# Attention stage of a four-layer graph kernel: score tiles handled in pairs, and layer 1's beta term as diagonal matrices

**Trace summary.** One profiled execution on the slowest core, in us unless ns is written; L12 is line 12 of the kernel. 1 busy time (PEld: TensorE's weight loads), 2 busy tenths in 40 slices (PEclk: granted clock), 3 DMA queues, 4 the chain that ended last, 5 costly groups with the idle time before them and its releaser, 6 DMA issues.

```text
span 995.5 us, 19959 instructions
## 1 busy us (share of the span) xinstructions
PE 881.7 (89%) x6528; PEld 513.1 (52%) x6528; DVE 645.5 (65%) x1902; ACT 511.8 (51%) x1124; POOL 322.2 (32%) x380
## 2 busy tenths in 40 slices
PE   0188989889898989888999999999999999999992
PEld 0155656556565656555455554454445555545551
DVE  5987988798889888888334432333214766754666
ACT  4878786778777778655311220111105466535334
POOL 3664454545445454443211121000002222212221
PEclk9999999999999999999999999999999999999997
DMA  7979595859595958200000000000000000000100
GB/s 222 278 224 247 173 261 156 231 154 263 152 253 148 248 171 240 65 1 2 1 1 1 1 1 1 1 1 1 1 1 1 1 1 1 1 1 1 43 22 22
DMA packets 84787, 89.36 MB, mean 90 GB/s; under 512 B 71296, under 2 KB 76544, under 8 KB 76544
## 3 DMA queue, kind: packets, MB, share of 16 engines
q1 hardware_dynamic: 81088, 88.09, 31.0%
q10 hardware_dynamic: 3648, 0.61, 0.3%
HBM read 69.81 MB, written 2.10 MB: 72 GB/s over the span
## 4 chain that ended last, share of the span: by engine, by line
PE 45%; issue 20%; DVE 17%; POOL 12%; DVEq 3%; ACT 1%; DMA 1%; ACTq 0%; POOLq 0%; SPq 0%
PE ps_acc L1212 26%; POOL e_parts L333 10%; PE ps_acc L1154 7%; PE ps_s L1140 5%; PE ps_t L1212 3%; DVE e_parts L763 3%; DVE ps_s L757 2%; POOL hyp L361 2%; PE ps_s L1280 1%; DVE ez L687 1%; PE ps_s L1243 1%; PE ps_t L1268 1%; DMA x<-in_x 1%; PE ps_s L1277 1%; ACT e_parts L557 1%
## 5 line engine op out<-in xcount | busy, mean ns | idle before, releaser
L333 POOL CAST e_parts<-ez 128x512 f16<-128x512 f32 x256 | 190.4, 746 | 213.4 <-ACT ez L484 203.4
L1154 PE MATMUL ps_acc<-h_a,e_parts 128*128 128x129 f16 x3072 | 223.3, 222 | 38.4 <-DVE e_parts L763 23.0
L1154 PEld LDWEIGHTS ps_acc<-h_a,e_parts 128*128 128x128 f16 x3072 | 191.8, 98 | 124.6 <-DVE e_parts L763 61.9
L484 ACT ACTIVATE ez<-ps_s,scal 128x512 f32<-128x512 f32 x256 | 191.4, 771 | 68.5 <-DVE ps_s L757 68.4
L763 DVE TENSOR_TENSOR e_parts<-ez,e_parts 128x512 f16<-128x512 f32 x256 | 189.0, 739 | 46.3 <-POOL e_parts L333 46.3
L1140 PE MATMUL ps_s<-u_t 128*128 (+1 forms) x768 | 211.3, 385 | 7.2 <-ACT ez L484 6.8
L1212 PE MATMUL ps_acc<-adj_t,stage 128*128 128x512 fp8e4 x896 | 199.9, 379 | 0.0
L757 DVE TENSOR_TENSOR ps_s<-ps_s,adj_t 128x512 f32<-128x512 f32 x256 | 176.6, 690 | 9.7 <-PE ps_s L1140 7.7
L1212 PE MATMUL ps_acc<-adj_t,h_a 128*128 128x512 fp8e4 x768 | 169.3, 379 | 0.0
L438 ACT ACTIVATE bytes<-stage 128x1024 uint8<-128x1024 f32 x128 | 134.3, 1049 | 35.8 <-DMA stage<-in_adj 35.8
L1212 PEld LDWEIGHTS ps_acc<-adj_t,stage 128*128 128x128 f16 x896 | 86.8, 98 | 97.6
(11 more groups left out here) (159 smaller groups left out, 752.5 us busy)
## 6 DMA issues: line engine op xcount, KB each, us to landing
stage<-in_adj SPq DMA_DIRECT2D x64, 1024.0 KB, 5.5
x<-in_x SPq DMA_DIRECT2D x4, 512.0 KB, 9.9
out<-x SPq DMA_DIRECT2D x8, 256.0 KB, 2.2
adj_t<-bytes SPq DMA_TRANSPOSE x64, 3.2
kernel_sb<-in_L_gnn_kernel ACTq DMA_DIRECT2D x1, 64.0 KB, 6.6
w_sb<-in_L_gnn_W ACTq DMA_DIRECT2D x1, 64.0 KB, 7.4
embed_top<-in_L_gnn_embed ACTq DMA_DIRECT2D x1, 64.0 KB, 7.9
embed_top<-in_L_gnn_layer ACTq DMA_DIRECT2D x1, 64.0 KB, 6.7
```

The source lines that it names most:

```text
L333: g.tensor_copy(e_parts[:, HI, s % RING, :], ez[:, s % RING, :]).then_inc(ehi_done, 1)
L484: a.activation(ez[:, s % RING, :], ps_s[:, s % RING, :], ACT.Exp, scale=beta_s, bias=shift_c).then_inc(exp_done, 1)
L1154: last = t.matmul(att_acc[:, b, 0:D + 1], e_parts[:, re, s % RING, P * b:P * (b + 1)], h_a[:, s, rh, 0:D + 1], start=(s == 0 and n == 0 an ...
```

**Starting point.**

- time, median of three (lowest to highest): 1001.25 us (991.61 to 1002.87)
- profiled execution: time, span: 997.35 us, 995.5 us
- mean granted TensorE clock: 0.986 of full speed
- busy over the span: TensorE, VectorE, ScalarE, GpSimd: 89%, 65%, 51%, 32%
- 160 to 260 us (attention): TensorE, VectorE, ScalarE, GpSimd busy, DMA share: 88.86, 84.79, 77.13, 48.57 us, 0.75
- 540 to 640 us (layer 0 aggregates): TensorE, VectorE busy: 100.00, 37.35 us
- chain that ended last, over the whole span: TensorE 45%, issue 20%, VectorE 17%, GpSimd 12%
- 896 aggregate matmuls, 512 columns wide (line 1212, layers 0 and 2): 199.9 us busy

**Reference program.**

```python
# layer 0, h = relu(layernorm(x))
deg = clip(adj.sum(axis=1), 1.0); dis = deg ** -0.5
diffusion = (dis[:, None] * adj * dis[None, :]) @ h - h
sim = h @ h.T / (norms[:, None] * norms[None, :])
attn = softmax(beta * sim * adj, axis=1)
x = x + diffusion + sigmoid(alpha) * (attn @ h - h)
# layer 1, h = relu(layernorm(x))
inv_deg = 1.0 / (sum(adj, axis=1) + beta)
agg = adj @ h + beta[:, None] * h
x = x + inv_deg[:, None] * agg @ kernel + bias
```

**Change tried.** Scores go into three pairs of PSUM banks (the two of `ps_t` are added to the four of `ps_s`). One mask product and one exp take a pair of tiles, 1024 wide; the high and low parts stay 512 wide with four buffers. VectorE does the mask product of the next pair ahead of the two low parts of this one, and TensorE issues the scores of two tiles, then the products of two. The accumulators are first copied to SBUF, and the softmax division reads the copy. The first mask product waits for the transposes of half a chunk, where it waited for a whole one; ScalarE casts one quarter (128x1024) after every exp, twelve pairs ahead. All loops of the attention are written out. In layer 1 the turn of h and its product with the weights are gone; ScalarE and VectorE build the high and low parts of 128x128 diagonals of beta, and twelve matmuls to a chunk add beta times h to the aggregate.

```diff
-Z_AHEAD = 2
-EARLY = 2
-CAST_AT = [3 * m + r for m in range(HPC) for r in (1, 2)]
-HD_AT = [8 + 6 * m for m in range(4)]
+PAIRS = NP * NCH
+BANKS = 3
+CAST_AHEAD = 12
+SUM_AT = [7, 9, 11, 13]
+HD_AT = [8, 10, 12, 14]
+LOW_AT = [9, 11, 13, 15]
 FILL_AT = [27, 28, 29, 30]
...
-T_AFTER = ([w + 6 for w in W_0], (), [20, 25, 36, 41, 52, 57, 68, 73], ())
+T_AFTER = ((), (), [20, 25, 36, 41, 52, 57, 68, 73], ())
...
+        diag = u_t[:, :, :].rearrange("p r (k f) -> p r k f", f=D)
...
+        att_sb = sb("att_sb", [P, BC, D + 1])
...
+        score_banks = (ps_s[:, 0:2, :], ps_s[:, 2:4, :], ps_t[:, :, :])
...
-            def high_part(s, base):
-                pool.wait_ge(exp_done, base + s + RING + 1)
-                pool.wait_ge(e_used, base + s + 1)
-                g.tensor_copy(e_parts[:, HI, s % RING, :], ez[:, s % RING, :]
+            def high_part(g_s):
+                if g_s % 2 == 0:
+                    pool.wait_ge(exp_done, g_s // 2 + 1)
+                if g_s >= RING:
+                    pool.wait_ge(e_used, g_s - RING + 1)
+                g.tensor_copy(e_parts[:, HI, g_s % RING, :], ez[:, g_s % RING, :]
                               ).then_inc(ehi_done, 1)
-            def root_degree(i):
-                pool.wait_ge(pow_in, i + 1)
-                power(dis[:, ds(BC * i, BC)], neg_half).then_inc(pow_ok, 1)
-            for i in range(NCH - 1):
+            def root_degree(c):
+                pool.wait_ge(pow_in, c + 1)
+                power(dis[:, BC * c:BC * (c + 1)], neg_half).then_inc(pow_ok, 1)
+            for c in range(NCH):
                 for s in range(NB):
-                    high_part(s, NB * i)
-                    if s == 20:
-                        root_degree(i)
-            for s in range(NB):
-                high_part(s, NB * (NCH - 1))
-                if s == 6:
-                    root_degree(NCH - 1)
+                    high_part(NB * c + s)
+                    if s == (13 if c == NCH - 1 else 19):
+                        root_degree(c)
...
-            cast_half(0, 4)
             put_ut(0)
             put_ut(1)
-            cast_half(0, 5)
+            cast_half(4)
             put_ut(2)
             put_ut(3)
-            cast_half(0, 6)
+            cast_half(5)
             put_ut(4)
-            cast_half(0, 7)
             put_ut(5)
-            def exp_step(s, base):
-                act.wait_ge(z_done, base + s + 1)
-                act.wait_ge(elo_done, base + s + 1)
-                a.activation(ez[:, s % RING, :], ps_s[:, s % RING, :], ACT.Exp, scale=beta_s,
+            def exp_pair(p):
+                act.wait_ge(z_done, p + 1)
+                if p >= 2:
+                    act.wait_ge(elo_done, 2 * p - 2)
+                at = 2 * p % RING
+                a.activation(ez[:, at:at + 2, :], score_banks[p % BANKS], ACT.Exp, scale=beta_s,
                              bias=shift_c).then_inc(exp_done, 1)
             act.wait_ge(col_ok, 1)
-            with act.Fori(0, NCH - 1) as i:
-                for s in range(NB):
-                    exp_step(s, NB * i)
-                    if s in CAST_AT:
-                        m = CAST_AT.index(s)
-                        cast_quarter(i + 1, m // 2, m % 2)
...
-            for s in range(NB):
-                exp_step(s, NB * (NCH - 1))
-                if s in HD_AT:
-                    high_hd(HD_AT.index(s))
+            for p in range(PAIRS):
+                exp_pair(p)
+                if p + CAST_AHEAD < PAIRS:
+                    cast_quarter(p + CAST_AHEAD)
+                if p // NP == NCH - 1 and p % NP in HD_AT:
+                    high_hd(HD_AT.index(p % NP))
...
+            def diag_high(m):
+                for b in range(BC):
+                    k = ds(BC * m + b, 1)
+                    last = a.activation(diag[:, HI, k, :].rearrange("p a f -> p (a f)"), ident32,
+                                        ACT.Copy, scale=beta2[:, k])
+                last.then_inc(diag_hi, 1)
             def layer0_chunk(m, bank):
                 agg_evac(m, bank)
                 relu_chunk(m, m)
-                ht_evac(m)
+                diag_high(m)
...
-            def wait_turned(chunk):
-                for at in adj_turned:
-                    dve.wait_ge(at, 16 * HPC // 2 * (chunk + 1))
-            def z_step(s, base, col, chunk):
-                if s % NB == 0:
-                    wait_turned(chunk)
-                dve.wait_ge(s_done, base + s + 1)
-                k = s % NB
-                v.tensor_tensor(ps_s[:, s % RING, :], ps_s[:, s % RING, :],
-                                adj_u8[:, k // 2, col, k % 2], ALU.mult).then_inc(z_done, 1)
-            def low_part(s, base):
-                dve.wait_ge(ehi_done, base + s + 1)
-                v.tensor_tensor(e_parts[:, LO, s % RING, :], ez[:, s % RING, :],
-                                e_parts[:, HI, s % RING, :], ALU.subtract).then_inc(elo_done, 1)
-            def att_tail(i):
-                dve.wait_ge(e_used, NB * (i + 1) + RING)
-                v.reciprocal(rec, att_acc[:, :, D])
+            def z_pair(p):
+                c, k = p // NP, p % NP
+                if k % (NP // 2) == 0:
+                    for at in adj_turned:
+                        dve.wait_ge(at, 16 * (BC * c + BC // 2 * (1 + k // (NP // 2))))
+                dve.wait_ge(s_done, p + 1)
+                pair = score_banks[p % BANKS]
+                v.tensor_tensor(pair, pair, adj_u8[:, k, CW * c:CW * (c + 1), :]
+                                .rearrange("p i t -> p t i"), ALU.mult).then_inc(z_done, 1)
+            def low_part(g_s):
+                dve.wait_ge(ehi_done, g_s + 1)
+                v.tensor_tensor(e_parts[:, LO, g_s % RING, :], ez[:, g_s % RING, :],
+                                e_parts[:, HI, g_s % RING, :], ALU.subtract).then_inc(elo_done, 1)
+            def att_evac(c):
+                dve.wait_ge(e_used, NB * (c + 1))
+                v.tensor_copy(att_sb[:, :, :], att_acc[:, :, 0:D + 1]).then_inc(acc_free, 1)
+                dve.drain()
+            def att_tail(c):
+                v.reciprocal(rec, att_sb[:, :, D])
                 dve.drain()
                 v.tensor_scalar(rec, rec, sig_h, None, ALU.mult)
                 dve.drain()
                 for b in range(BC):
-                    xb = x[:, ds(BC * i + b, 1), :].rearrange("p a f -> p (a f)")
-                    last = v.scalar_tensor_tensor(xb, att_acc[:, b, 0:D], rec[:, b:b + 1], xb,
-                                                  ALU.mult, ALU.add)
-                    if b % 2:
-                        last.then_inc(acc_free, 1)
-            def degrees(i):
-                cut = ds(BC * i, BC)
-                dve.wait_ge(cast_done, HPC * (i + 1) + 2)
+                    xb = x[:, BC * c + b, :]
+                    v.scalar_tensor_tensor(xb, att_sb[:, b, 0:D], rec[:, b:b + 1], xb,
+                                           ALU.mult, ALU.add)
+                dve.drain()
...
-            for s in range(Z_AHEAD):
-                z_step(s, 0, slice(0, CW), 0)
-            for s in range(EARLY):
-                z_step(s + Z_AHEAD, 0, slice(0, CW), 0)
-                low_part(s, 0)
             x_minus_h(slice(NP - 2, NP), slice(NB - BC, NB))
-            with dve.Fori(0, NCH - 1) as i:
-                for s in range(EARLY, NB + EARLY):
-                    z_s = s + Z_AHEAD
-                    z_step(z_s, NB * i, ds(CW * (i + z_s // NB), CW), i + z_s // NB)
-                    low_part(s, NB * i)
-                    if s == 16:
-                        degrees(i)
-                    if s == EARLY + 2:
-                        x_minus_h(ds(2 * i, 2), ds(BC * i, BC))
-                att_tail(i)
-            for s in range(EARLY, NB):
-                if s + Z_AHEAD < NB:
-                    z_step(s + Z_AHEAD, NB * (NCH - 1), slice(CW * (NCH - 1), N), NCH - 1)
-                low_part(s, NB * (NCH - 1))
-                if s == EARLY:
-                    degrees(NCH - 1)
-                if s + 1 in HD_AT:
-                    sum_hd(HD_AT.index(s + 1))
-                if s - 3 in HD_AT:
-                    low_hd(HD_AT.index(s - 3))
+            z_pair(0)
+            for p in range(PAIRS):
+                c, k = p // NP, p % NP
+                if p + 1 < PAIRS:
+                    z_pair(p + 1)
+                if c and k == 0:
+                    att_evac(c - 1)
+                low_part(2 * p)
+                low_part(2 * p + 1)
+                if c and k == 1:
+                    att_tail(c - 1)
+                if c < NCH - 1 and k == 3:
+                    x_minus_h(slice(2 * c, 2 * c + 2), slice(BC * c, BC * (c + 1)))
+                if k == (5 if c == NCH - 1 else 8):
+                    degrees(c)
+                if c == NCH - 1:
+                    if k == SUM_AT[0]:
+                        for at in adj_turned:
+                            dve.wait_ge(at, 16 * BC * NCH)
+                    if k in LOW_AT:
```

(154 more changed lines are left out.)

14 lines of the change are left out of this document (7 added, 7 removed).

**Forecast.** The prediction took TensorE (1.36 us a step) and VectorE (1.35) to bound the attention. From 1001 us it took 42 for the attention and 7 for layer 1, giving 952, then 955 with transfer waits; range 930 to 983 us.

**Effect.** The edit saved 5.3% of the run time.

| | before | after |
|---|---|---|
| median of four runs (lowest to highest) | 999.82 us (991.61 to 1002.87) | 946.02 us (944.67 to 947.26) |
| ratio, 95% interval | | 0.9474 [0.9414, 0.9534] |
| span of the profiled execution | 995.5 us | 943.3 us |
| run of 96 layer 0 aggregates starts (chain) | 478.33 us | 432.77 us |
| from there to the end | 517.2 us | 510.5 us |

The account below looks back on a forecast made before the run.

Parts of the forecast that it names:

- Its step of 1.43 us: Attention stage: a step was to take 1.43 us instead of 1.595, saving 0.165 us on each of 256 steps.
- the floor of 1.36: Attention stage: TensorE's need per step, 0.69 us for twelve products plus 0.67 for three 512-wide matmuls; VectorE needed 1.35.
- The sum of 42 us for the attention: Attention stage: total saving expected, 256 steps at 0.165 us each.
- The 7 us for layer 1: Layer 1, where TensorE is full: saving expected from building beta's diagonals, about 7 us.
- the terms that it named, 8.5 and 5.0 less 5.5: Layer 1: 8.5 and 5.0 us of matmuls go, and 96 narrow ones come at some 5.5 us.
- the 0.23 us a step: Attention stage: the difference between the measured step and the engines' need, about 0.23 us, taken as waiting.
- a ring of waits: Attention stage: VectorE waited 29.4 us for GpSimd's high part and TensorE for VectorE, in 260 us.
- a longer lead of the mask product: Attention stage: with a duo ahead, exp and high parts run under VectorE's two low parts, ending most of the wait.
- Transfers, an allowance that was not needed: Adjacency transfers, denser in time: a little added for waits on them, taking 952 us to 955.
- The wide mask product: oversized: VectorE in the attention: saves about one fixed cost per pair, 1.25 us for two against 1.38.
- The copy of the accumulators: wrong sign: Attention chunk ends: copying the accumulators shortens the wait there, counted within the 42 us.
- The rival, contention: Attention: every low part takes 1.05 us, 1.78 a step, 46 us more, about 1040 us; slower by over 1%: 0.03.

**Why the prediction was right, and for which part of it by another cause.**

**Main cause.** The attention gained 45.6 us, and nearly all of it hangs on the even spacing of ScalarE's casts of the adjacency matrix. Putting the bursts back into the new kernel, and nothing else, brought the time from 946.0 to 987.8 us: 41.7 us are gone. The spacing does not give all of that by itself. Evening the casts out in the old kernel, with the mask product waiting for half a chunk at a time, brought it from 996.9 to 975.0 us, 21.9. So about half of the gain comes with the spacing alone, about half needs the spacing together with the new arrangement (pairs, wide operations, more banks, the copy, written-out loops), and that arrangement without the spacing is worth some 4 us. Before, sixteen casts to a chunk came in the first 24 of its 32 steps. There the transfers ran at 238 to 257 GB/s (shares of 0.86 to 0.91), and where ScalarE caught up with them a cast waited 1.2 to 1.8 us for its half row block, with three exps behind it in ScalarE's order: such steps took 1.9 us, where TensorE alone needs 1.34. At the end of each chunk the transfers fell to 62 to 140 GB/s.

**The time and the step.** The forecast of 955 us with 930 to 983 held 946. Its step of 1.43 us came out as 1.429. That is luck in the last digits: the 0.07 us above the floor of 1.36 that it had worked out for TensorE and VectorE were taken from no row. The sum of 42 us for the attention measured 45.6, of which 1.4 lie ahead of the first mask product. The 7 us for layer 1 measured 6.7 in all that follows; the terms that it named, 8.5 and 5.0 less 5.5, give 8.0. Right sizes are no proof of the reason.

**The reason for the idle time: wrong.** The prediction put the 0.23 us a step down to a ring of waits between VectorE, ScalarE and GpSimd, and expected a longer lead of the mask product to end it. The bursts of casts made that wait, and the lead does not end it. With the casts alone evened out in the old kernel, and no longer lead, VectorE's wait for GpSimd went from 29.4 to 1.2 us in 260; with the longer lead of the new kernel in place and the bursts back, it was 25.7. Letting the old kernel's mask product run three tiles ahead made it 2.65% slower: VectorE then waited 34.9 us for scores, and TensorE's clock fell more often. In the new kernel two pairs of score banks did as well as three (946.16 us).

**Transfers, an allowance that was not needed.** The prediction added 3 us for waits on transfers, as they come denser in time. On average they rose from 207 to 230 GB/s, since the same bytes go with shorter steps, but ScalarE's wait for them did not rise (23.3 and 21.8 us in 260 us). What changed is what such a wait costs. In the kernel before three exps and two casts filled 4.19 us of ScalarE (181.76 to 185.95), more than TensorE's three steps of 1.34, so every wait came on top. In the kernel after, an exp of a pair and its cast take 2.14 us (a cast at 193.70, the next at 195.84) of the pair's 2.86, so waits of 1.5 to 1.7 us ahead of every fourth cast, as from 171 to 194 us, can be made up; that is an estimate from these rows.

**The clock, which the prediction left out.** TensorE's granted clock fell from its 2.4 GHz level to that of 1.2 GHz (0.50) for 3.4 us four times in the attention before, and not once in the attention after. Chunks with such a fall took 52.9, 52.9 and 50.8 us, those between them 49.9 to 50.0. By this comparison some 7 of the 45.6 us go with the falls, an estimate and not tried by itself. The new kernel with bursts had one fall, and so had the old kernel with even casts: the 41.7 us are not the clock's, but a part of the 21.9 may be.

**The wide mask product: oversized.** It was to save 0.13 us a pair, some 17 us of VectorE's work. A wide one takes 1.221 us and a narrow one 0.686; undone in the new kernel it cost 1.8 us. But consecutive operations overlap: in the kernel after, the wide product and the next operation start 1.14 us apart, and two narrow ones take 1.21 us in the kernel before, so that 0.07 us a pair is what the width can give.

**The copy of the accumulators: wrong sign.** It was to shorten the wait at chunk ends. That wait fell from 2 us on TensorE's side to 0.8, but with the division straight out of PSUM the new kernel took 938.9 us, 7.1 less. Seven copies of 0.7 us on an engine that is 95% busy would be 4.9 of these, by estimate, and the division's four operations took 343 ns each out of PSUM where they took 404 out of the copy. The division also stood earlier in VectorE's order there; the shares were not taken apart.

**The rival, contention, did not come true, and is real.** The prediction's way to a longer time was that every low part (VectorE's subtraction) would take 1.05 us, slowed from outside; the new kernel has 728 ns. In the old kernel with even casts it was 833 ns, and with two mask products and two low parts in turn 868, with the high part (GpSimd's cast) at 956 ns. That order cost 31.4 us against the even casts alone; how much of this is contention is open. The Trainium skill, "SBUF — State Buffer", section "Who interferes with whom", states that a VectorE instruction with two SBUF inputs contends with a GpSimd instruction that reads SBUF, and that the port pair they share is an exclusive lock. The trace agrees: a low part that began 0.11 us behind a high part of 0.61 us took 1.05 us and ended 0.55 us behind it, and a high part that began 0.12 us behind a low part of 0.68 us took 1.03.

**What stays open.** The new step is 0.074 us shorter than that of the evened old kernel (1.429 and 1.503), and VectorE's low part 0.105 us. In which part of the new arrangement this lies was not found: mask width (1.8 us), exp width (5.9 us) and the third pair of banks (0.1 us), each undone by itself, do not add up to it. The mask product's lead of a whole pair, the scores issued by twos and the loops written out were not undone by themselves; for the last, the waits of TensorE's weight loads that have no releaser but issue went from 11.0 us in 260 (7.8 in the evened old kernel) to 1.0. That the new arrangement keeps low and high parts apart is read from the means, and not tried by itself.

**What to carry to other kernels.**

When a stream of transfers feeds a stage, look at its rate within a period, and not only at its mean: a mean share of 0.73 hid stretches at 0.91, in which the consumer waited and held up what stood behind it, and others at 0.15. Spread what consumes the stream over the whole period, above all where the consumer shares an in-order engine with the critical chain. Where the last link of a chain waits for an engine that is itself idle, follow it to the first one before choosing a remedy.

**What the runs showed of the hardware.**

- VectorE's subtraction of two SBUF operands and GpSimd's cast from SBUF cost each other time: 0.68 and 0.61 us apart. Whichever started some 0.1 us behind the other took longer, 1.05 and 1.03 us, and the first kept its time.
- Back-to-back VectorE operations overlap: mask products of 0.686 and 1.221 us hold the engine for 0.61 and 1.14 us.
- TensorE's clock was granted at 0.50 (1.2 GHz) for 3.4 us four times in the attention before, and at 1.00 (2.4 GHz) throughout it after. The first three falls came 0.1 to 1.1 us after TensorE had ended a wait of 1.97 or 1.98 us for the division at a chunk's end; after the same wait at 216.87 us it did not fall. Within a fall twelve products took 1.51 us, elsewhere 0.85.
